# Query projection and cross attention as one program, with the scores of two heads on half arrays

### Which function is being tuned?

```python
q = (query @ Wq + bq).reshape(b, s, NUM_HEADS, KEY_SIZE)      # 16 heads of 64
k = (key @ Wk + bk).reshape(b, key.shape[1], NUM_HEADS, KEY_SIZE)
v = (value @ Wv + bv).reshape(b, value.shape[1], NUM_HEADS, VALUE_SIZE)
logits = jnp.einsum('bshd,bShd->bhsS', q, k) / np.sqrt(KEY_SIZE).astype(np.float32)
weights = jax.nn.softmax(logits, axis=-1)
attn = jnp.einsum('bhsS,bShd->bshd', weights, v).reshape(b, s, NUM_HEADS * VALUE_SIZE)
return attn @ Wo + bo
...
x = x + _L0_xattn_ref(_layernorm(x, axis=-1), ctx_1024, ctx_1024, ...)   # x (4, 128, 512), ctx (4, 2048, 512)
```

### What was edited?

The two programs become one, `cross_attention`, with a fixed plan (`Plan`) of all 128 steps.

- At the start, the first batch's 16 value chunks are interleaved on TensorE with the transposes of the tokens and the 8 query products. The weights for it are split from tiles that alias later ones; query buffers go from four to two.
- PSUM: one ring of three banks serves keys, values and outputs; two banks serve the scores, one per head; two the transposes, one the output of the pair.
- Scores: before, each head's keys lay as high part and low part on the two halves of the partitions, and two products on all 128 rows (one with the query's high, one with its low part) made the four terms. After, high and low keys of both heads lie in two full tiles; each head has three products (high-high, low-high, high-low) on its own 64 rows, the two heads in turn into two banks. A step has six products in place of four, and they come after all 12 key products and not between and behind two halves of them.
- Key evictions: one 128x512 instruction each on ScalarE and VectorE per step, where there were two of 64x512 on each.
- The low parts of the context: the odd chunks go to GpSimd. Context chunks are loaded singly (256 KB, before 512 KB).
- Queries are loaded with one transfer per pair instead of four. The spreading of the reciprocal sums goes ahead of the pair's last four weighing products.

```diff
+        self.first = []
+        for j, chunks in enumerate(((0, 1, 2), (3, 4), (5,), (6, 7), (8,), (9, 10), (11,), (12, 13), (14,), (15,))):
+            self.first += [("v", 0, n) for n in chunks]
+            if j == 0:
+                self.first.append(("x",))
+            elif j <= NP:
+                self.first.append(("q", j - 1))
...
-    KB, QB, TB, OB = 0, 2, 3, 5
+    RB, RING, SCB, TB, OB = 0, 3, 3, 5, 7
...
-            def score(b, t, h):
-                i = t // SB
-                if t % SB == 0 and h == 0:
-                    reach(pe, X.q_in[i % 2], b, 64 * (i // 2 + 1))
-                reach(pe, klo_done, b, 2 * t + h + 1)
-                reach(pe, qk_out, b, 2 * t + h)
-                for l in range(2):
-                    mm = nc.tensor.matmul(ps[:, QB], q[:, i % 2, h, l], kst[:, t % 2, h], start=l == 0, stop=l == 1)
-                mm.then_inc(qk_psum.sem, 1)
+            def scores(t):
+                i = t // SB
+                if t % SB == 0:
+                    pe.wait_ge(q_in[i % 2], 16 * (i // 2 + 1))
+                if t == 0:
+                    pe.wait_ge(qlo_done, NP)
+                pe.wait_ge(klo_done, t + 1)
+                if t > 0:
+                    pe.wait_ge(s_out, 2 * t)
+                for m, (l, a) in enumerate(((0, 0), (1, 0), (0, 1))):
+                    for h in range(2):
+                        rows = slice(h * HD, (h + 1) * HD)
+                        mm = nc.tensor.matmul(ps[:, SCB + h], q[rows, i % 2, l], kst[rows, t % 2, a], start=m == 0, stop=m == 2)
+                        if m == 2:
+                            mm.then_inc(s_psum, 1)
...
+            for t in range(LAST + 1):
+                w = t - G.LAG_WEIGH
+                if 0 <= w and t <= TOTAL:
+                    transpose_probs(w)
+                if t < TOTAL:
+                    keys(t)
+                if 1 <= t <= TOTAL:
+                    scores(t - 1)
+                if t >= TOTAL and w + 1 < TOTAL:
+                    transpose_probs(w + 1)
+                if 0 <= w < TOTAL:
+                    weigh(w)
+                for item in G.products[t]:
+                    if item[0] == "v":
+                        value_chunk(item)
+                    else:
+                        out_product(item)
...
-                    for h in range(2):
-                        rows = slice(h * HD, (h + 1) * HD)
-                        nc.scalar.activation(kst[rows, m % 2, h], ps[rows, KB + m % 2], ACT.Identity,
-                                             bias=bkT[rows, m // SB:m // SB + 1]).then_inc(khi_done.sem, 1)
+                    nc.scalar.activation(kst[:, t % 2, 0], ps[:, RB + G.ring_at["k", t] % RING], ACT.Identity,
+                                         bias=bkT[:, i % NP:i % NP + 1]).then_inc(khi_done, 1)
...
+                    nc.vector.scalar_tensor_tensor(kst[:, t % 2, 1], ps[:, RB + G.ring_at["k", t] % RING],
+                                                   bkT[:, i % NP:i % NP + 1], kst[:, t % 2, 0].bitcast(F32),
+                                                   ALU.add, ALU.subtract).then_inc(klo_done, 1)
...
+                    if item[0] == "ctx":
+                        if item[2] % 2:
+                            chunk_rest(item[1], item[2])
```

More of the change, by code:

```diff
@@ L29, in __init__ @@
         self.NB, self.TQ, self.D = x.shape
-        self.S = ctx.shape[1] * 2 * P
+        self.S = ctx.shape[1] * P
         self.C = self.D // P
@@ L138 @@
[L138 to L156, removed]
@@ L384, in cross_attention @@
+PRE = [("wv", 0, c) for c in range(4)] + [("wk", 0), ("wk", 1)]
+def cross_attention(nc, Z, M, x, ctx_in, Wq, bq, Wk, bk, Wv, bv, Wo, bo, q_s, late_loads):
+    NB, C, NP, S, SB, NC, D, HD, HALF, HW = Z.NB, Z.C, Z.NP, Z.S, Z.SB, Z.NC, Z.D, Z.HD, Z.HALF, Z.HW
+    TOK = NB * P
     SCALE = HD ** -0.5
-    STEPS = NP * SB
-    LAG_SCORE, LAG_EXP, LAG_WEIGH = 1, 5, 6
-    LAST = STEPS + LAG_WEIGH
     ROUNDS = 2 * SB
-    KB, QB, TB, OB = 0, 2, 3, 5
-    FIRST = LAST + 1 - STEPS
-    v = lambda half, first, last: [("v", half, c) for c in range(first, last)]
@@ L452, in step_splits @@
-    def step_splits(t, more):
-        return [item for item in splits.get(t, []) if more or not T.early(item)]
-    def own(b, n):
-        return ((b, 0), n) if n < STEPS else ((b, 1), n - STEPS)
-    def exists(n, more):
-        return 0 <= n and (n < STEPS or more)
-    def run(eng, step):
-        for t in range(FIRST):
-            step(0, t, True)
-        for b in range(NB - 1):
-            for t in range(FIRST, LAST + 1):
-                step(b, t, True)
-        for t in range(FIRST, LAST + 1):
-            step(NB - 1, t, False)
+    G = Plan(Z)
@@ L516, in start @@
-        def start(eng, *counts):
-            for s in counts:
-                eng.sem_inc(s.sem, 1)
-        block = ctx.enter_context(nc.Block())
+        stats, mv = sb("stats", [P, NB, 6]), sb("mv", [P, NB, 2])
+        var, std, rstd = sb("var", [P, NB]), sb("std", [P, NB]), sb("rstd", [P, NB])
+        wq = at("wq", [P, C, HW], prob_at)
+        xn = at("xn", [P, NB, D], prob_at + 4 * C * HW)
+        xnT = at("xnT", [P, C, TOK], prob_at + 4 * C * HW + 4 * NB * D)
+        raw = at("raw", [P, len(PRE), BANK], wo_at)
@@ L572, in _, with bank_free @@
         @block.tensor
         def _(pe):
-            def v_chunk(c, bank):
-                pairs = [(0, 0), (0, 1), (1, 0)]
-                for m, (a, w) in enumerate(pairs):
-                    for k in range(C):
-                        mm = nc.tensor.matmul(ps[:, bank], ctxT[:, a, k, c * P:(c + 1) * P], wv[:, w, k],
-                                              start=m == 0 and k == 0, stop=m == 2 and k == C - 1)
-                mm.then_inc(ring_psum.sem, 1)
-            def project(t, first, last):
-                i, s = divmod(t, SB)
+            def bank_free(item):
+                n = G.ring_at[item]
+                if n >= RING:
+                    old = G.ring[n - RING]
+                    if old[0] == "k":
+                        pe.wait_ge(klo_done, old[1] + 1)
+                    elif old[0] == "v":
+                        pe.wait_ge(v_out, NC * old[1] + old[2] + 1)
+                    else:
+                        pe.wait_ge(o_out, G.outs.index(old) + 1)
+                return RB + n % RING
@@ new lines, in value_chunk @@
+            def value_chunk(item):
+                _, h, n = item
+                bank = bank_free(item)
+                if n == 0:
+                    weight_lo(pe, ("wv", h, C - 1))
+                if h == 0:
+                    chunk_lo(pe, 0, n)
+                terms = [(a, w, k) for a, w in ((0, 0), (0, 1), (1, 0)) for k in range(C)]
+                for m, (a, w, k) in enumerate(terms):
+                    mm = nc.tensor.matmul(ps[:, bank], ctxT[:, a, k, n * P:(n + 1) * P], wv[:, w, k],
+                                          start=m == 0, stop=m == len(terms) - 1)
+                mm.then_inc(v_psum, 1)
@@ new lines, in out_product, with keys @@
+            def out_product(item):
+                _, b, first, last = item
+                bank = bank_free(item)
+                pe.wait_ge(wo_in, 16)
+                pe.wait_ge(attn_done, NP * b + last)
+                for i in range(first, last):
+                    mm = nc.tensor.matmul(ps[:, bank], attnT[:, i], wo[:, i], start=i == first, stop=i == last - 1)
+                mm.then_inc(o_psum, 1)
+            def keys(t):
+                b, s, i = t // STEPS, t % SB, t // SB
+                bank = bank_free(("k", t))
+                if t % STEPS < SB:
+                    chunk_lo(pe, b, SB * s + SB - 1)
+                if s == 0:
+                    weight_lo(pe, ("wk", i))
@@ L696, in _ @@
-            run(pe, step)
+                if t % SB == 0:
[11 more added lines that the diff above has]
+                            mm.then_inc(s_psum, 1)
@@ new lines, in transpose_probs @@
+            def transpose_probs(w):
+                i, s = divmod(w, SB)
+                for half in range(2):
+                    n = 2 * w + half
+                    pe.wait_ge(exp_done, 2 * w + 2)
+                    if n >= 2:
+                        pe.wait_ge((te_done, to_done)[half], w)
+                    for m in range(4):
+                        c, h = 4 * s + 2 * half + m // 2, m % 2
+                        mm = nc.tensor.transpose(ps[:, TB + half, m * P:(m + 1) * P], prob[:, i % 2, h, c * P:(c + 1) * P], ident[:])
+                    mm.then_inc(t_psum, 1)
@@ new lines, in weigh @@
+            def weigh(w):
+                i, s = divmod(w, SB)
+                for half in range(2):
+                    if s == 0 and half == 0 and i > 0:
+                        pe.wait_ge(o_free, i)
+                    if s == SB - 1 and half == 1:
+                        pe.wait_ge(rinv_done, i + 1)
+                        for h in range(2):
```

(121 more changed lines are left out.)

787 lines of the change are left out of this document (281 added, 506 removed).

### What does the profiler show before the change?

How to read it: one execution, slowest core, us unless ns; L and a number is a source line. 1 busy time by engine, 2 the same in 40 slices (tenths; PEclk the granted TensorE clock), 3 DMA queues, 4 the chain that set the end, 5 groups by cost and what they waited for, 6 DMA issues and landing times. The chain is left out here.

```text
span 1563.4 us, 22385 instructions
## 1 busy us (share of the span) xinstructions
PE 1477.6 (95%) x8308; PEld 1157.5 (74%) x8308; DVE 883.5 (57%) x1810; ACT 600.7 (38%) x1238; POOL 129.4 (8%) x114
## 2 busy tenths in 40 slices
PE   6799999989999999899999998999999979799999
PEld 3587778767777777677777766778787657588777
DVE  4445643664466447544754565456436565566779
ACT  2224632652256227422642364246315533421120
POOL 3001100100010001000100010001000022200012
PEclk9899999999999999999999998999999978889999
DMA  6501100031011001210100022011002030022210
GB/s 247 190 8 28 41 15 7 28 109 41 7 39 38 14 8 55 88 34 8 48 21 14 14 88 75 7 28 35 8 1 88 28 95 28 2 94 95 85 51 28
DMA packets 49258, 75.71 MB, mean 48 GB/s; under 512 B 8976, under 2 KB 25392, under 8 KB 48384
## 3 DMA queue, kind: packets, MB, share of 16 engines
q1 hardware_dynamic: 47824, 70.29, 14.2%
q0 software_dynamic: 1328, 3.99, 0.8%
HBM read 69.01 MB, written 5.24 MB: 47 GB/s over the span
## 5 line engine op out<-in xcount | busy, mean ns | idle before, releaser
L587 PE MATMUL b_ps<-ctxT,wk 128*128 128x512 f32 x1536 | 417.3, 408 | 20.0 <-DVE ctxT L189 10.4
L578 PE MATMUL b_ps<-wv,ctxT 128*128 128x512 f32 x1536 | 368.3, 398 | 0.0
L587 PEld LDWEIGHTS b_ps<-ctxT,wk 128*128 128x128 f32 x1536 | 286.3, 193 | 81.2 <-DVE ctxT L189 11.9
L578 PEld LDWEIGHTS b_ps<-wv,ctxT 128*128 128x128 f32 x1536 | 286.6, 188 | 71.7 <-issue 7.1
L823 DVE TENSOR_SCALAR_CACHE_REDUCE b_prob<-b_ps 128x512 f32<-128x512 f32 x256 | 176.9, 691 | 240.3 <-PE b_ps L599 240.3
L747 ACT ACTIVATE b_kst<-b_ps,b_bkT 64x512 fp32r<-64x512 f32 x256 | 175.0, 683 | 253.3 <-PE b_ps L587 250.1
L728 ACT COPY b_pT<-b_ps 128x512 f32<-128x512 f32 x128 | 75.2, 587 | 415.8 <-PE b_ps L608 413.9
L773 DVE COPY b_V<-b_ps 128x512 f32<-128x512 f32 x128 | 88.6, 692 | 251.0 <-PE b_ps L578 250.9
L837 DVE SCALAR_TENSOR_TENSOR b_kst<-b_ps,b_bkT,b_kst 64x512 fp32r<-64x512 f32 x256 | 191.8, 749 | 16.8 <-ACT b_kst L747 8.4
L738 ACT ACTIVATE b_prob<-b_prob,b_negm 128x512 f32<-128x512 f32 x256 | 182.9, 717 | 1.5
L599 PE MATMUL b_ps<-b_kst,q 128*128 128x512 f32 x512 | 162.9, 400 | 17.3 <-DVE b_prob L823 17.0
(11 more groups left out here) (199 smaller groups left out, 1208.9 us busy)
## 6 DMA issues: line engine op xcount, KB each, us to landing
stage<-in_ctx SPq DMA_DIRECT2D x32, 512.0 KB, 3.4
q<-q_s SPq DMA_DIRECT2D x128, 64.0 KB, 2.4
stage<-in_Wk SPq DMA_DIRECT2D x30, 256.0 KB, 2.9
stage<-in_Wv SPq DMA_DIRECT2D x28, 256.0 KB, 3.6
w_rows<-in_self_w SPq DMA_DIRECT2D x4, 1024.0 KB, 5.0
w_tiles<-in_q_proj SPq DMA_DIRECT2D x16, 256.0 KB, 3.6
w_tiles<-in_k_proj SPq DMA_DIRECT2D x16, 256.0 KB, 3.1
w_tiles<-in_v_proj SPq DMA_DIRECT2D x16, 256.0 KB, 3.3
```

The costliest lines, as they stand in the source:

```text
L578: mm = nc.tensor.matmul(ps[:, bank], ctxT[:, a, k, c * P:(c + 1) * P], wv[:, w, k], start=m == 0 and k == 0, stop=m == 2 and k == C - 1)
L587: mm = nc.tensor.matmul(ps[:, KB + t % 2], wk[:, i % 2, w, k], ctxT[:, a, k, s * BANK:(s + 1) * BANK], start=m == 0, stop=m == len(terms) - 1)
```

### How fast was the old version?

| | before |
|---|---|
| median of 3 runs | 1563.4 us (1557.82 to 1565.12) |
| span of the profiled execution | 1563.4 us (its own time 1565.21 us) |
| TensorE matmul busy | 1477.6 us (95%) |
| TensorE weight load busy | 1157.5 us (74%) |
| VectorE busy | 883.5 us (57%) |
| ScalarE busy | 600.7 us (38%) |
| GpSimd busy | 129.4 us (8%) |
| mean granted TensorE clock | 0.969 of full |

### Did it help?

Faster: a run takes 3.6% less time than it did.

The kernel after takes 1504.38 us (median of 4 runs, 1501.51 to 1506.65) against 1560.88 us before in the same comparison (median of 4, 1557.82 to 1565.12): the ratio is 0.9635, with a 95% interval of 0.9602 to 0.9669. The profiled executions span 1504.2 and 1563.4 us, 59.2 us apart.

The account below looks back on a forecast made before the run. The prediction took TensorE to bound the kernel where the change acts. Scores 20, start 10 and boundaries 15 us sum to 45 us off 1563.4, about 1518 us, between 1485 and 1580.

Parts of the forecast that it names:

- Scores, 20 us saved forecast: Cross attention's score products: six on 64 rows take 0.84 us instead of 1.00, 0.16 us saved over 128 steps, 20 us.
- The inference that two heads overlap on row halves: Score products: row halves run side by side like the weighing's column halves, so three pairs cost 3 x 0.23 us.
- the change of shape: Score products on TensorE: changing the array's shape was put at about 0.15 us within the 0.84 us.
- Start, 10 us forecast: Kernel start: interleaved value chunks remove TensorE's 9.62 us gap between projection and keys; about 10 us saved.
- Boundaries, 15 us forecast: Batch boundaries: about 15 of 27 us of waits go, as VectorE loses evictions and low parts and scores get two banks.
- The strongest way to the other side: Scores: row halves run one after another, 70 us more, less 25 us from the rest, about 1608 us; slower given 0.16.

### Why was the prediction right on the sum and wrong on its parts?

Forecast were 1518 us, faster, within 1485 to 1580; measured were 1504.4 us, 56.5 us less than before where 45 had been summed. The direction holds, but the terms do not carry it as they were said to: one of 20 us came out at next to nothing, one of 15 us at 45, and one of 12 us was not in the sum. That the sum came near is in part luck.

**The main cause is the boundary between batches, about 45 us.** Before, TensorE stopped there inside a step, because the second head's score product shares a PSUM bank with the first head's and waits for its eviction by VectorE; VectorE in its turn stood behind the split of the next context, whose load came late. A wait of 4.33 us and a stretch at a granted clock of 0.52 after it belong to one such place. The three cycles from one batch's output product to the next took 900.6 us before and 845.8 us after. Of these 54.8 us, 9.4 are the reciprocal sums (below), so about 45 us are the boundaries' own: 26.4 us of waits (16.0 for score evictions, 10.4 for the context's low parts), and some 19 us in which products took longer, at a granted clock of 0.98 over the cycles against 1.00 after.

- The load plan is shown as a cause in the old kernel: two weight tiles loaded one context block later gave 16.0 us, and the new kernel's plan for the context as a whole 18.9 us (1539.8 against 1558.6 us); by the three cycles both gave 20 us.
- The rest, about 25 us, is the second head's wait for the first head's eviction, with the slower products behind it: with the new plan alone, 14.3 us of such waits remained in the three cycles, and no others but those ahead of the reciprocal sums.
- Two changes take that wait away, and either does most of it without the other. With a bank for each head and VectorE's old, heavier work put back (two key evictions of 64 rows in place of one of 128, all low parts of the context and none on GpSimd), the cycles were 4.4 us longer (the kernel 1508.1 us): no product waits for an eviction inside the step. With the lighter work and one bank put back, the low parts of the context behind the evictions as in the old kernel, they were 6.4 us longer (1514.1 against 1502.5 us). So the 25 us cannot be shared out between the two. The ring of three banks for keys, values and outputs and the single loads of context chunks were not run alone.
- The order in VectorE's queue decides what a single bank costs: with the low parts ahead of the evictions, the new kernel's order, one bank cost 49.4 us, and 76.8 us together with the heavier work. The old kernel did not have that order.

**Scores, 20 us saved forecast: next to nothing measured.** The forecast was 0.84 us for the six products in place of 1.00 us, as "3 x 0.23 us plus about 0.15 us for changing the array's shape". The inference that two heads overlap on row halves, drawn from the column halves of the weighing, was right, and so was the rate: the two products of a pair start 3 ns apart, and the third pair follows the second by 0.24 us. The step that failed is the change of shape, for which no row gave the 0.15 us. In a step the first pair comes 0.32 us after the last key product in place of 0.23, the second pair 0.34 us after the first, and the weighing 0.33 us after the third. The four full products have the last of these too (0.32 us); the other two, 0.09 and 0.10 us, take back nearly all of the one product (0.23 us) that is saved. With four full products put back, which leave out the separation of the heads, the keys and scores of a step took 3.86 us instead of 3.88, and the kernel 1502.5 us, not slower. An ordinary step took 5.75 us before and after. The Trainium skill, page "TensorEngine Tiling (Array Packing)", section "Key Properties", says that a change of the tiling mode, and not just of the tile, drains TensorE. The 0.09 us more between the keys and the first pair agree with it, though no run here separates a drain from other causes. What the layout did bring is on the other engines: one key eviction each of 128 rows in place of two of 64.

**Start, 10 us forecast: 9.5 us measured** at the first batch's step 24, of which four pairs' reciprocal sums are about 1.6 us. The reason given was that the gap of 9.62 us between query projection and keys goes. It went, but the waits of the start as a whole shrank little: 12.35 and 5.69 us against 10.44, 0.99, 0.78 and 9.62 us before. What else was won is that no key products run slowly behind the gap (18 of them took 7.23 us, at a granted clock of 0.57). That the number agrees is in part luck. Taking the interleaving of values and query products out again cost 5.2 us (1509.6 us); TensorE's first product then came at 17.34 us and not at 12.35.

**Boundaries, 15 us forecast: 45 us.** The step that failed was to take "about 15 us" of 27 us of waits, because VectorE loses work and the scores get two banks. Both were right as reasons, but the size had no working behind it: all 26 us of waits in the cycles went. It left out the slower products after a wait, 19 us, and the load plan, since the wait was not followed to its end: the chain led through VectorE's and ScalarE's queues to a load that could not start.

**Left out of the sum: the reciprocal sums.** Moving the spreading of the reciprocals ahead of the last weighing products changed a pair's end from 1.62 to 1.24 us; put back, it cost 12.4 us (1516.8 us), nearly 0.39 us for each of 32 pairs. The diff showed the move, and the trace before showed the wait for the weighing, 4.9 us in 31 places; the sum had no term for it.

**The strongest way to the other side**, row halves running one after another at about 1608 us, did not come about.

### What carries over to other kernels?

A wait that a profile puts down to an eviction can end at a load: follow it through the queue of the engine that made it, and the queue behind that, before pricing it by the engine's load. A second PSUM bank pays where a product waits inside a step for an eviction, since it takes the other engine's whole queue off TensorE's path; how much depends on what stands ahead of the eviction in that queue (49.4 or 11.6 us here). Where two changes of a diff remove the same wait, putting one of them back shows little of either. Two products on half arrays overlap fully, but the change of shape around a group of six took back what they saved; a short group in such a layout is to be judged by the evictions that it saves.

### What did the runs show of the hardware that was not expected?

- Two products of 64 rows and 512 columns on the two row halves started 3 ns apart, and the next pair 0.235 us later, as long as one full product (0.227 us in the run with four full ones; medians of 122 steps). The first pair came 0.32 us after the last full product of the keys, where a full product came after 0.23.
- Four small products placed behind a group of weighing products, with a wait for the last of them, cost 0.38 us more than among them (1.62 and 1.24 us), although their own wait shows as 0.16 us.
- After one wait of 4.33 us the granted clock of the next 6 us was 0.52, and transposes took 1.63 us instead of 0.84. At the start of the new kernel it was 1.00 right behind the wait of 12.35 us, and 0.78 over the stretch from 22.97 to 38.25 us, which holds a wait of 5.69 us.
